# Later bias and rhs fetches, scales through GpSimd's queue, and row-wise mixer queries in a fused graph layer

### Which function is being tuned?

```python
xn = _layernorm(x)
# graph attention: two chained projections for each of q, k, v, mask from 3,072 edges
q2 = (xn @ wq.T + bq) @ wiq.T + biq        # k2, v2 alike
attn = softmax(q2 @ k2.T / 8 + mask)       # 16 heads of 64
gnn = (attn @ v2) @ wo.T + bo
# mixer: linear attention and a small feed-forward
qkv = _layer_norm(xn, g1, be1) @ qkv_w + qkv_b          # q, k, v: "mq", "mk", "mv"
qf, kf = elu(q) + 1, elu(k) + 1
y = (qf @ (kf.T @ v)) / max(qf @ sum(kf), 1e-6)
m = xn + y @ out_w + out_b                              # "ow"
mix = m + gelu(_layer_norm(m, g2, be2) @ w1 + b1) @ w2 + b2
x = x + gnn + mix
# int8 product with rhs (1024 x 1024), a scale for each row of x and each column of rhs
x = x + int8_matmul(_layernorm(x), rhs)
```

### Which lines change?

The mixer's query weight "mq" joins the split weights and is projected as rows, copied by ScalarE and transposed on TensorE. So there are 48 units in place of 40, and the points at which they are split are new. GpSimd's queue issues the accumulating loads of `out_b`, `bo` and `b2` later, and takes over the load of the inverse scales `rinv` from ScalarE's. The edge keys are computed one stage earlier on TensorE, `src_hot` and several small operations stand elsewhere on VectorE, and the scaling, clipping and rounding of rhs have new places. The core of the diff:

```diff
-SPLIT = ["mk", "mv", "ow", "v2", "wo"]
+SPLIT = ["mk", "mq", "mv", "ow", "v2", "wo"]
...
+        mq_rows = late[0:N, E // 2:E // 2 + D]
...
@@ gpsimd
             pool.wait_ge(ev("edge_ps"), 1)
             pool.dma_start(rhs_stage[:, 0, :], rhs_cols[0]).then_inc(ev("rhs_full0"), 16)
+            pool.wait_ge(ev("kf_rows"), 2)
+            pool.dma_start(rhs_stage[:, 1, :], rhs_cols[1]).then_inc(ev("rhs_full1"), 16)
+            for c in range(2, 4):
+                pool.wait_ge(ev("rhs_amax"), c - 1)
+                pool.dma_start(rhs_stage[:, c % 2, :], rhs_cols[c]).then_inc(ev(f"rhs_full{c % 2}"), 16)
+            pool.wait_ge(ev("mk_feat"), 1)
+            pool.memset(kv_ext, 0.0).then_inc(ev("kv_zero"), 1)
+            pool.wait_ge(ev("chunk_done"), chunk_count("q2", 0))
             pool.wait_ge(ev("ln_done"), 2)
             pool.wait_ge(ev("xn_tr"), 2)
             pool.dma_start(xn_rows[:, :], row_vectors[4], accum_op=ALU.add).then_inc(ev("xn_outb"), 16)
-            pool.wait_ge(ev("kf_rows"), 2)
-            pool.dma_start(rhs_stage[:, 1, :], rhs_cols[1]).then_inc(ev("rhs_full1"), 16)
-            pool.dma_start(base_rows[:, :], row_vectors[2], accum_op=ALU.add).then_inc(ev("base"), 16)
-            for c in range(2, 4):
-                pool.wait_ge(ev("rhs_amax"), c - 1)
-                pool.dma_start(rhs_stage[:, c % 2, :], rhs_cols[c]).then_inc(ev(f"rhs_full{c % 2}"), 16)
             for c in range(2):
                 pool.wait_ge(ev("rhs_amax"), c + 3)
                 pool.dma_start(rhs_stage[:, c, :], rhs[c]).then_inc(ev(f"rhs_full{c}"), 16)
+            pool.wait_ge(ev("scales_stored"), 16)
+            pool.dma_start(rinv[:, :], rhs_scales[1:2, :].to_broadcast([P, D])).then_inc(ev("rinv_rows"), 16)
+            pool.wait_ge(ev("chunk_done"), chunk_count("ow", 3))
+            pool.dma_start(base_rows[:, :], row_vectors[2], accum_op=ALU.add).then_inc(ev("base"), 16)
+            pool.wait_ge(ev("rhs_rounded"), 1)
+            pool.dma_start(rhs_stage[:, 0, :], rhs[2]).then_inc(ev("rhs_full0"), 16)
...
@@ scalar
+            high_weights(20, 21)
+            for h in range(2):
+                act.wait_ge(ev("chunk_done"), chunk_count("mq", 3))
+                A.activation(mq_rows[:, h * HALF:(h + 1) * HALF], bank[h][0:N, :], ACT.Copy).then_inc(ev("mq_rows"), 1)
+            high_weights(21, 24)
+            for h in range(2):
+                act.wait_ge(ev("mq_tr"), h + 1)
+                add_bias((4, 5), h, mqT, "mqb", "mqT")
...
             act.dma_start(rhs_scales.rearrange("t (p j) -> p t j", p=P), rsc8[:, :, :]).then_inc(ev("scales_stored"), 16)
+            high_weights(24, 29)
+            for h in range(2):
+                act.wait_ge(ev("y_tr"), h + 1)
+                A.activation(y_parts[:, TPB * h:TPB * (h + 1), 0, 0:N], tiles(Y_BANKS[h]), ACT.Copy).then_inc(ev("y_high"), 1)
             act.wait_ge(ev("mq_feat"), 1)
             act.wait_ge(ev("chunk_done"), chunk_count("q2", 1))
             add_bias((0, 1), 0, q2T, "biq", "q2T")
-            high_weights(16, 17)
-            for h in range(2):
-                act.wait_ge(ev("y_tr"), h + 1)
-                A.activation(y_parts[:, TPB * h:TPB * (h + 1), 0, 0:N], tiles(Y_BANKS[h]), ACT.Copy).then_inc(ev("y_high"), 1)
-            act.wait_ge(ev("scales_stored"), 16)
-            act.dma_start(rinv[:, :], rhs_scales[1:2, :].to_broadcast([P, D])).then_inc(ev("rinv_rows"), 16)
-            high_weights(17, 22)
+            high_weights(29, 30)
...
@@ vector
-            V.tensor_tensor(src_hot, iota_c, spread(esrc, N), ALU.is_equal).then_inc(ev("src_hot"), 1)
...
             V.scalar_tensor_tensor(code[:, :], dup[:, :], 0.0, code[:, :], ALU.is_equal, ALU.mult).then_inc(ev("code"), 1)
+            low_weights(0, 1)
+            dve.wait_ge(ev("ln_high"), 1)
+            V.tensor_tensor(ln_parts[:, :, 1, 0:N], lnT[:, :, :], ln_parts[:, :, 0, 0:N], ALU.subtract)\
+                .then_inc(ev("ln_low"), 1)
+            low_weights(1, 2)
             V.tensor_tensor(dst_val, dst_val, spread(code[:, :], N), ALU.mult).then_inc(ev("dst_val"), 1)
+            V.tensor_tensor(src_hot, iota_c, spread(esrc, N), ALU.is_equal).then_inc(ev("src_hot"), 1)
+            low_weights(2, 4)
...
-            low_weights(16, 22)
+            low_weights(29, 32)
             scale_rhs(0)
-            low_weights(22, 24)
-            scale_rhs(1)
...
                 V.tensor_tensor(y1_rows[:, cs], bank[2 + h][0:N, :], xn_rows[:, cs], ALU.add).then_inc(ev("y1_rows"), 1)
+            scale_rhs(1)
...
@@ tensor
-            project_T("q", xnT, (2, 3), 2)
-            project_T("q", xnT, (2, 3), 3)
             keys(0)
+            project_T("q", xnT, (2, 3), 2)
+            project_T("q", xnT, (2, 3), 3)
+            keys(1)
             project_T("k", xnT, (0, 1), 0)
-            keys(1)
+            keys(2)
             project_T("k", xnT, (0, 1), 1)
             project_T("k", xnT, (0, 1), 2)
-            keys(2)
             project_T("k", xnT, (0, 1), 3)
...
             for q in range(4):
-                project_T("mq", lnT, (0, 1), q)
+                project_rows("mq", ln_parts, (0, 1), q)
+            pe.wait_ge(ev("mq_rows"), 2)
+            rows_to_T(mq_rows, (4, 5), "mq_tr")
...
@@ kernel
-        "mq": blocks_T(qkv[:, 0:D]), "mk": blocks_rows(qkv[:, D:2 * D]), "mv": blocks_rows(qkv[:, 2 * D:3 * D]),
+        "mq": blocks_rows(qkv[:, 0:D]), "mk": blocks_rows(qkv[:, D:2 * D]), "mv": blocks_rows(qkv[:, 2 * D:3 * D]),
```

More of the change, by code:

```diff
@@ L271, in _ @@
                                pattern=[[-1, P]], channel_multiplier=1).then_inc(ev("ident"), 1)
+            pool.iota(node_iota[:, :], [[1, N]], base=0, channel_multiplier=0,
+                      allow_small_or_imprecise_dtypes=True).then_inc(ev("node_iota"), 1)
             pool.affine_select(out=upper[:, :], in_=upper[:, :], compare_op=ALU.is_ge, fill=0.0, base=-1,
@@ L394, in _ @@
             A.activation(sp_a[:, :], etw_sb[:, :], ACT.Abs).then_inc(ev("etw_abs"), 1)
[L395 to L408, removed]
+            act.wait_ge(ev("edge_rows_loaded"), 16)
+            A.activation(keyrow, edge_row_i, ACT.Copy).then_inc(ev("keyrow"), 1)
             act.wait_ge(ev("cols_loaded"), 16)
@@ L412, in _ @@
             A.activation(ln_parts[:, :, 0, 0:N], lnT[:, :, :], ACT.Copy).then_inc(ev("ln_high"), 1)
-            high_weights(4, 8)
+            act.wait_ge(ev("chunk_done"), chunk_count("q", 1))
+            add_bias((2, 3), 0, qT, "bq", "qT")
+            high_weights(0, 2)
+            act.dma_start(mkb_rows, row_vectors[0]).then_inc(ev("mk_bias_loaded"), 16)
+            act.dma_start(mvb_rows, row_vectors[1]).then_inc(ev("mv_bias_loaded"), 16)
+            act.wait_ge(ev("chunk_done"), chunk_count("q", 3))
@@ L414, in _ @@
+            add_bias((2, 3), 1, qT, "bq", "qT")
+            act.wait_ge(ev("etw_abs"), 1)
+            A.activation(sp_b[:, :], sp_a[:, :], ACT.Exp, scale=-1.0).then_inc(ev("etw_exp"), 1)
+            high_weights(2, 6)
+            act.wait_ge(ev("chunk_done"), chunk_count("k", 1))
+            add_bias((0, 1), 0, kT, "bk", "kT")
+            high_weights(6, 10)
             act.wait_ge(ev("chunk_done"), chunk_count("k", 3))
             add_bias((0, 1), 1, kT, "bk", "kT")
+            high_weights(10, 20)
@@ new lines, in _ @@
+            act.wait_ge(ev("etw_exp"), 1)
+            A.activation(sp_a[:, :], sp_b[:, :], ACT.Ln, bias=1.0).then_inc(ev("etw_ln"), 1)
+            high_weights(20, 21)
[6 more added lines that the diff above has]
+                add_bias((4, 5), h, mqT, "mqb", "mqT")
@@ L459, in _ @@
             A.activation(warm[:, 3:4], eps[:, :], ACT.Exp).then_inc(ev("warm"), 1)
-            round_rhs(2)
             act.wait_ge(ev("chunk_done"), chunk_count("k2", 3))
             add_bias((0, 1), 1, k2T, "bik", "k2T")
-            round_rhs(3)
+            affine_half(0, (2, 3), ln2T, "g2", "be2", "ln2_tr", "ln2T")
+            affine_half(1, (2, 3), ln2T, "g2", "be2", "ln2_tr", "ln2T")
+            round_rhs(2)
             softmax_exp(0)
             softmax_exp(1)
+            softmax_exp(2)
+            high_weights(32, 34)
             values_half(0)
-            high_weights(24, 26)
-            softmax_exp(2)
-            high_weights(26, 28)
+            round_rhs(3)
+            high_weights(34, 35)
             softmax_exp(3)
-            high_weights(28, 29)
+            high_weights(35, 36)
             values_half(1)
-            high_weights(29, 31)
+            high_weights(36, 39)
             turned_probs(0)
             turned_probs(1)
+            act.wait_ge(ev("mv_rows"), 2)
+            act.wait_ge(ev("scales_stored"), 16)
+            act.dma_start(rscale[:, :], rhs_scales[0:1, :].to_broadcast([N, D])).then_inc(ev("rscale_rows"), 16)
             turned_probs(2)
-            high_weights(31, 34)
-            act.wait_ge(ev("mv_rows"), 2)
-            act.dma_start(rscale[:, :], rhs_scales[0:1, :].to_broadcast([N, D])).then_inc(ev("rscale_rows"), 16)
```

(97 more changed lines are left out.)

61 lines of the change are left out of this document (11 added, 50 removed).

### What does the profiler show before the change?

How to read it: one execution, slowest core, us unless ns; L and a number is a source line. 1 busy time by engine, 2 the same in 40 slices (tenths; PEclk the granted TensorE clock), 3 DMA queues, 4 the chain that set the end, 5 groups by cost and what they waited for, 6 DMA issues and landing times.

```text
span 192.2 us, 3317 instructions
## 1 busy us (share of the span) xinstructions
PE 178.4 (93%) x1342; PEld 162.2 (84%) x1342; DVE 132.0 (69%) x241; ACT 101.0 (53%) x182; POOL 12.3 (6%) x28
## 2 busy tenths in 40 slices
PE   7799999958999999998998778999999999999993
PEld 7699989856889998897997657999999878899663
DVE  3685465399902599876750979460695899899874
ACT  3460007941505909401052948969699999991010
POOL 3000000003002011015000001200000000000002
PEclk9999999995799999999999999999999999999999
DMA  5999999999999999999999999999977899000002
GB/s 145 362 409 419 426 419 343 292 346 316 297 417 346 302 387 419 423 423 421 420 314 422 409 428 353 326 326 416 419 261 266 331 428 320 38 0 3 0 0 82
DMA packets 10066, 59.96 MB, mean 312 GB/s; under 512 B 1762, under 2 KB 2146, under 8 KB 3394
## 3 DMA queue, kind: packets, MB, share of 16 engines
q1 hardware_dynamic: 7700, 48.08, 63.7%
q0 software_dynamic: 1600, 9.96, 16.1%
q10 hardware_dynamic: 752, 1.71, 2.9%
HBM read 58.96 MB, written 0.40 MB: 309 GB/s over the span
## 4 chain that ended last, share of the span: by engine, by line
PE 38%; DMA 26%; DVE 18%; ACT 11%; issue 4%; SPq 1%; POOL 0%; DVEq 0%; ACTq 0%
PE bank L890 13%; DMA rhs_scales<-rsc 7%; DMA rhs_stage<-rhs 6%; PE bank L908 6%; PE bank L909 5%; PE bank L910 5%; DMA rhs_stage<-rhs_cols 5%; DMA rinv<-rhs_scales 4%; DVE w_lo L552 4%; DVE ramax L587 3%; DMA edge_i<-edge_cols 3%; ACT kvz L364 3%; PE bank L1085 3%; DVE rhs_stage L605 2%; ACT w_hi L338 2%
## 5 line engine op out<-in xcount | busy, mean ns | idle before, releaser
L338 ACT ACTIVATE w_hi<-ring 128x1024 fp32r<-128x1024 f32 (+2 forms) x41 | 40.5, 1035 | 34.9 <-DMA ring<-weights 20.4
L552 DVE TENSOR_TENSOR w_lo<-ring,w_hi 128x1024 fp32r<-128x1024 f32 (+2 forms) x41 | 46.8, 1191 | 8.7 <-ACT w_hi L338 8.5
L890 PEld LDWEIGHTS bank<-xnT,ring 128*128 128x128 f32 x384 | 43.5, 192 | 2.9 <-issue 1.3
L890 PE MATMUL bank<-xnT,ring 128*128 128x96 f32 x384 | 44.6, 276 | 1.2 <-DVE xnT L659 0.9
L908 PE MATMUL bank<-w_hi,y_parts 128*128 128x512 f32 (+1 forms) x96 | 36.2, 377 | 4.9 <-DVE w_lo L552 4.9
L909 PE MATMUL bank<-w_lo,y_parts 128*128 128x512 f32 (+1 forms) x96 | 35.1, 366 | 0.0
L910 PE MATMUL bank<-w_hi,y_parts 128*128 128x512 f32 (+1 forms) x96 | 35.0, 364 | 0.0
L908 PEld LDWEIGHTS bank<-w_hi,y_parts 128*128 128x128 f32 x96 | 18.8, 196 | 8.6 <-DVE w_lo L552 5.0
L910 PEld LDWEIGHTS bank<-w_hi,y_parts 128*128 128x128 f32 x96 | 18.9, 196 | 2.9
L909 PEld LDWEIGHTS bank<-w_lo,y_parts 128*128 128x128 f32 x96 | 18.9, 197 | 2.6
L605 DVE TENSOR_TENSOR rhs_stage<-rhs_stage,rinv 128x2048 f32<-128x2048 f32 x4 | 9.2, 2290 | 9.0 <-DMA rhs_stage<-rhs 7.7
(11 more groups left out here) (179 smaller groups left out, 186.4 us busy)
## 6 DMA issues: line engine op xcount, KB each, us to landing
ring<-weights SPq DMA_DIRECT2D x44, 1024.0 KB, 9.4
rhs_stage<-rhs_cols POOLq DMA_DIRECT2D x4, 1024.0 KB, 8.5
rhs_stage<-rhs POOLq DMA_DIRECT2D x4, 1024.0 KB, 10.9
ring<-weights SPq DMA_DIRECT2D x2, 512.0 KB, 5.8
x_rows<-row_vectors POOLq DMA_DIRECT2D x2, 384.0 KB, 12.8
rinv<-rhs_scales ACTq DMA_DIRECT2D x1, 512.0 KB, 8.6
x_rows<-x_in SPq DMA_DIRECT2D x2, 192.0 KB, 2.6
rhs_stage<-row_vectors ACTq DMA_DIRECT2D x1, 384.0 KB, 9.1
```

Source lines behind the costliest of these rows:

```text
L338: A.activation(w_hi[:, u % PART_BUFS, cs], unit(u)[:, cs], ACT.Copy).then_inc(ev("w_high"), 1)
L552: V.tensor_tensor(w_lo[:, u % PART_BUFS, cs], unit(u)[:, cs], w_hi[:, u % PART_BUFS, cs], ALU.subtract).then_inc(ev("w_low"), 1)
L890: ins = T.matmul(tiles(banks[j // TPB])[:, j % TPB, :], slot(w, q)[:, ((j % 2) * KT + k) * P:((j % 2) * KT + k + 1) * P], src[:, k, :], st ...
```

### What were the times without the change?

| | |
|---|---|
| median of 3 runs | 194.66 us (194.41 to 196.02) |
| the profiled execution | 194.02 us, span 192.2 us, mean granted TensorE clock 0.982 |
| busy: PE, DVE, ACT, POOL | 178.4 (93%), 132.0 (69%), 101.0 (53%), 12.3 us (6%) |
| DMA | 59.96 MB, mean 312 GB/s |
| high parts, `w_hi` (L338, ScalarE) | 41 of 1,035 ns in the mean |
| low parts, `w_lo` (L552, VectorE) | 41 of 1,191 ns in the mean |
| ring weights, 1 MB each | 9.4 us from issue to landing |
| store of the scales (`rhs_scales<-rsc`, 8 KB) | 14.2 us from issue to landing |
| load of the inverse scales (`rinv<-rhs_scales`) | 8.6 us |
| accumulating bias rows into `x_rows` (384 KB each) | 12.8 us |

### Faster or slower?

New time over old: 0.967, so faster.

| | before | after |
|---|---|---|
| median | 195.05 us (4 runs, 194.41 to 196.02) | 188.81 us (4 runs, 188.01 to 189.31) |
| ratio, 95% interval | | 0.967 (0.962 to 0.973) |
| profiled execution, span | 194.02, 192.2 us | 188.77, 187.0 us |
| mean granted clock | 0.982 | 0.990 |
| busy DVE, ACT | 132.0, 101.0 us | 141.2, 111.1 us |

The change made the kernel 3.3% faster. In the kernel after, L902 is `project_T`, L920 to L922 are the three products of `project_rows`, L343 and L558 make the high and low parts, L912 is `rows_to_T`, and L425 copies the query rows.

A forecast was written before the change was run, and what follows sets the result against it. TensorE was taken to bound the kernel from 10 to 175 us. Gains of 12.8 us less a 1.3 us wait gave 11.5; with 4 to 5 us given back, about 7 us was left: 187.5 us, range 184.0 to 191.5.

The forecast's parts named there:

- Edge keys earlier: TensorE's edge-matrix wait (2.2 us), a short weight wait (0.8) and the slow clock behind (3.1) would go.
- The part at "ow": Splitting weights of "ow" sooner on ScalarE and VectorE would remove TensorE's two long waits for low halves, 4.1 us.
- Query rows: Mixer's query projection: 48 products (11.0 us) and eight transposes (0.66 us) replace 128 records (2 x 7.15 us), saving 2.6 us.
- one wait that nothing covers: In the mixer's query projection, TensorE would wait for two 96x512 copies out of PSUM, estimated from 1.26 us.
- 4 to 5 us given back to late weights: DMA engines busy 0.97 to 0.99 with no byte removed, so late weights would take 4 to 5 us of the gain.
- A slower end by new waits in in-order lists: In-order engines wait for something late, TensorE stands still, its clock falls: 196.5 us; chance of over 1% slower 0.05.

The follow-up runs named there:

- bias additions early: Kernel after with the accumulating loads of out_b and bo put back to their old, early places in GpSimd's queue: 193.78 us, ratio 1.002.
- mixer's queries as columns: Kernel after with the mixer's query projection in its old form (weight blocks stationary, float32, no split, copy or transposes): 190.01 us, ratio 0.975.

### Why was the prediction right in its time and wrong in several of its steps?

**The main cause.** The kernel went from 195.05 to 188.81 us because two accumulating DMAs of 384 KB (`out_b`, `bo`) no longer run between 44 and 71 us beside the weights, and the new orders of the engines use the weights that come sooner. With these two DMAs alone put back early the changed kernel took 193.8 us, ratio 1.002 (0.997 to 1.007): the whole gain was gone. Its traces show how: ScalarE waited for late chunks of "mv" ahead of the copies of the query rows, TensorE stood 7.9 us in place of 3.4, and its first product of "ow" came 5.4 us later, with the same 86.8 to 86.9 us from there to the end. The rate was 321 GB/s in 36 to 54 us and 356 in 54 to 66 before, and is 395 and 419 after. About half of this is the two DMAs: from 36 to 66 us the weight ring moved 6.73 MB before, 9.84 after, and 8.19 with the two put back. The rest came with earlier edge keys and the other orders (7.66 MB with the edge part alone). The late DMAs are a condition, and not enough by themselves. On the kernel before, the edge part together with the late DMAs gave 1.011 (0.997 to 1.025), because the mixer's kv products still began at 87.2 us: their input `mv_rows` stood in VectorE's list behind the fourth maximum of rhs, whose columns landed at 83 us. The changed kernel makes `mv_rows` ahead of it, at 80.3 us, and began the kv products at 83.6. What that one order is worth was not run.

**Edge keys earlier: 6.1 us forecast.** The size was right. "mk" began 3.1 us earlier and the granted clock in 44.5 to 58.5 us was 1.00 in place of 0.78. With this part alone "mk" ended 5.6 us earlier. But alone it gave 0.998: the first chunk of "mv" came at 61 us, ScalarE's exponential, VectorE's feature step and its maxima stood behind it in in-order lists, and the kv products began at 87.76 us as before.

**The part at "ow": 4.1 us forecast.** "ow" took 11.0 us in place of 15.7, so the size held. The reason did not. The prediction had ScalarE freed by moving the issue of `rinv` away from it, and VectorE's low parts made sooner. With that issue and the old order of "ow" put back, "ow" still ran without a wait and the kernel took 189.7 us, with the same 86.8 us from the first product of "ow" to the end. The 8 KB store took 9.8 us in place of 14.2 and was covered by another wait. With only the edge part on the kernel before, "ow" took 11.0 us as well. Alone on the kernel before, the part gave 1.008 (1.004 to 1.013), since TensorE then stood 3.7 us for the second layer norm.

**Query rows: 2.6 us saved less a wait of 1.3.** This step failed by its size: "one wait that nothing covers" measured 3.4 us. The two copies took 1.1 us, near the forecast. But ScalarE had late chunks of "mv", a table load and a logarithm ahead of them, and behind the wait TensorE's clock was 0.57 for 4 us (66.8 to 70.8): "mv" took 12.4 us in place of 11.0. From the first product of "mq" to that of "mv" it is 15.3 us in place of 14.2, so the stage lost 1.1 us where 1.3 us of gain were forecast. Forecast was the wait of a dependence; measured was that of a list. With the old form back the kernel took 190.0 us (0.975, 0.966 to 0.984), and since that interval overlaps 0.962 to 0.973 no gain from the new form is shown.

**4 to 5 us given back to late weights.** The allowance was near: of 11.5 us, 6.2 came. It was argued wrongly, and that it came near was partly luck. The prediction read a DMA share of 0.97 to 0.99 as saturation, where the same engines moved 421 GB/s in the changed kernel in place of 340, and named the later bias additions as one way among two for weights to come sooner, with no term in the sum. With them undone, all the other terms together brought nothing. The give-back itself is seen in waits: the 3.4 us and its clock, 1.5 us at the kv step, and 1.5 us ahead of "v" for k2 and the layer norm. Weights were late in the first of these only. From the first product of "k2" to the end, 2.6 us of the gain were lost again (7.8 to 5.2).

**A slower end by new waits in in-order lists (196.5 us).** It did not come for this change. Its mechanism is seen in two others: the part at "ow" alone (ratio 1.008, a new wait of 3.7 us), and the edge part with the late DMAs (1.011, whose interval holds 1; a new wait of 4.4 us and a clock of 0.74 in 145 to 158 us).

**Still open.** How the 6.2 us divide among the orders of ScalarE, VectorE and TensorE that use the rate was not measured part by part, nor were the late DMAs run alone on the kernel before. Whether a load costs more for accumulating or for its rows of 4 KB was not separated beyond the 1.4 to 1.6 us of a plain load of the same size. Removing bytes of rhs to see the rate by itself was not tried.

### What carries over to other kernels?

In a kernel fed by a stream, read GB/s beside the DMA share. Where a stretch has share 1 and 320 GB/s, and others reach 420, the view by queue shows which transfers to suspect, and moving one may be worth more than a shorter product. When two engines split weights in order, ask of every small step what late chunk stands ahead of it in its list; moving a step past one chunk only shows the next. And test a part both ways, alone on the kernel before and undone in the kernel after: here two parts run alone gave nothing, and one part undone took all.

### What did the runs show that was not expected?

An accumulating DMA of 0.39 MB cost 3.0 us of all sixteen engines in the kernel before and 2.0 us where it was put back into the kernel after; 0.39 MB without accumulation cost 1.4 to 1.6 us and 1.05 MB of rhs columns 2.5 us. The busy share did not tell them apart. A store of 8 KB took 14.2 us to land in the kernel before and 9.8 us in the kernel after, both beside full queues, and between 8.3 us (bias additions early) and 14.2 us (mixer's queries as columns) in the other kernels. During a standstill of 7.9 us on TensorE its granted clock fell to 0.50, which is 1.2 GHz, and stayed there for 4.6 us of work behind it (71.4 to 76 us); behind one of 3.4 us it was 0.57 over 4 us.
